# Expert layers of a graph network: bias rows and gates move to the slots, and results are added in DRAM

## The edit

The selector products and their bf16 parts go. GpSimd gathers for each slot a 128x1024 tile with the expert's up bias in every place, and a 128x256 one with the down bias, by indirect DMAs with the slot's expert as index. VectorE adds the up bias to the product in PSUM and writes to SBUF, from where ScalarE's activation reads; in L2_ffn the gate product of VectorE then reads SBUF too. The gates are carried to the places of the slots by 22 products more per layer (three bf16 parts), ScalarE multiplies the down bias by the gate, and VectorE's copy of the result becomes `result * gate + scaled bias`. The residual is stored to DRAM in the graph layer ahead (11 stores), each slot's rows are added to it there by an accumulating indirect DMA, one after the other, and at the end `resid` is loaded back, with no arithmetic after it but the statistics.

```diff
         def load_results(q, x):
...
+            q.wait_ge(ml[x].acc_stored, 16 + mb[x]["acc_stored"] + 16 * TILES)
             for c, (t0, w_) in enumerate(GROUPS):
-                for which in range(2):
...
-                    q.dma_start(gathered[:, t0:t0 + whole, which, :], y_rows[base_ + t0 * P:base_ + (t0 + whole) * P, :]
...
+                q.dma_start(resid[:, t0:t0 + whole, :],
+                            acc_rows[t0 * P:(t0 + whole) * P, :].rearrange("(t p) n -> p t n", p=P)).then_inc(y_loaded[c], 16)
...
+        def store_resid(q, x):
+
+            for r in range(TILES):
+                q.wait_ge(gs.mixed_taken, gb[x]["mixed_taken"] + r + 1)
+                q.dma_start(acc_rows[r * P:(r + 1) * P, :], resid[:, r, :]).then_inc(ms.acc_stored, 16)
 
         def moe_tensor(pe, x, rows_base):
...
+            pe.wait_ge(s.hot_ready, begun["hot_ready"] + 3)
+            for i in range(2 * TILES):
+                ins = pe.matmul(psum[:, 7, 0:3 * SLOTS], place_hot[:, i, :],
+                                gate_vals[:, i, :, :].rearrange("p c k -> p (c k)"), start=i == 0, stop=i == 2 * TILES - 1)
+            ins.then_inc(s.mapped, 1)
...
             def up(k, parity):
...
-                    pe.matmul(psum[:, c, :], one(sel_rows[:, e, :]), bias_rows24[:, cols], start=False, stop=True).then_inc(
-                        s.h_ready, 1)
...
+                    ins.then_inc(s.h_ready, 1)
...
-                pe.matmul(o, one(sel_rows[:, e, :]), bias_rows24[:, 1024:1024 + D], start=False, stop=True).then_inc(s.y_ready, 1)
...
             def active(k, c):
 
-                a.wait_ge(s.h_ready, begun["h_ready"] + k * 2 + c + 1)
+                a.wait_ge(s.h_biased, begun["h_biased"] + k * 2 + c + 1)
...
+            def scale_bias(k, parity, half):
...
+                a.activation(bias_down[parity][:], bias_down[parity][:], ACT.Copy,
...
         def moe_vector(v, x, inst):
...
+            v.wait_ge(s.gate_step, begun["gate_step"] + GATE_STEPS["split"])
+            for c in range(3):
+                ins = v.tensor_tensor(gate_vals[:, :, c, :], slot_hot[:], each(gate_parts[:, c], SLOTS), ALU.mult)
+            ins.then_inc(s.hot_ready, 1)
...
+            def biased(k, c, at, loads):
+
+                if c == 0:
+                    v.wait_ge(s.up_bias_loaded[at], begun["up_bias"][at] + (loads + 1) * 16)
+                v.wait_ge(s.h_ready, begun["h_ready"] + k * 2 + c + 1)
+                to = c if x == "L1_ffn" else 1 - c
+                v.tensor_tensor(slot_h[:, to * BANK:(to + 1) * BANK], psum[:, c, :],
+                                bias_ring[at][:, c * BANK:(c + 1) * BANK], ALU.add).then_inc(s.h_biased, 1)
...
-                v.tensor_copy(slot_y[:, parity, :], psum[:, 5, 0:D]).then_inc(s.y_kept, 1)
...
+                v.scalar_tensor_tensor(slot_y[:, parity, :], psum[:, 5, 0:D],
+                                       slot_gate[:, k:k + 1] if isinstance(k, int) else slot_gate[:, bass.ds(k, 1)],
+                                       bias_down[parity][:], ALU.mult, ALU.add).then_inc(s.y_kept, 1)
...
+            def step(k, parity, half, at, loads, first=False, last=False):
+
                 if not last:
                     keep_x(k + 1, 1 - parity)
+                biased(k, 0, at, loads)
+                if x == "L1_ffn":
+                    biased(k, 1, at, loads)
+                if not last:
                     up_lo(k + 1, 0, 1 - parity)
                 if x == "L2_ffn":
+                    biased(k, 1, at, loads)
                     gated(k)
                 if not last:
                     up_lo(k + 1, 1, 1 - parity)
...
-                    ins = v.scalar_tensor_tensor(resid[0:r_, t, :], gathered[0:r_, t, 0, :], gate[0:r_, t, 0:1],
-                                                 resid[0:r_, t, :], ALU.mult, ALU.add)
...
-                ins = v.tensor_tensor(resid[:, t0:t0 + whole, :], resid[:, t0:t0 + whole, :],
-                                      gathered[:, t0:t0 + whole, 1, :], ALU.add)
...
                     row_stats(v, t)
 
         def moe_pool(p, x):
...
             def store(k, parity):
-                p.indirect_dma_start(y_rows, bass.IndirectOffsetOnAxis(target_row[:, k:k + 1], 0),
-                                     slot_y[:, parity, :], None).then_inc(s.y_stored[parity], 16)
...
+                if k == 0:
+                    p.wait_ge(s.acc_stored, 16 + begun["acc_stored"] + 16 * TILES)
+                else:
+                    p.wait_ge(s.y_stored[1 - parity], begun["by_parity"][1 - parity] + 16 * ((k - 1) // 2 + 1))
+                p.indirect_dma_start(acc_rows, bass.IndirectOffsetOnAxis(target_row[:, k:k + 1], 0),
+                                     slot_y[:, parity, :], None, compute_op=ALU.add).then_inc(s.y_stored[parity], 16)
...
+            def load_up_bias(k):
+
+                p.indirect_dma_start(bias_ring[k % ring], None, d[MOE[x][1]],
+                                     bass.IndirectOffsetOnAxis(slot_expert[:, k:k + 1].bitcast(U32), 0)).then_inc(
+                    s.up_bias_loaded[k % ring], 16)
...
             for k in range(SLOTS):
...
                 if k + 3 < SLOTS:
                     p.wait_ge(s.x_turned, begun["x_turned"] + k + 2)
                     load(k + 3, (k + 3) % 2)
+                if k + ring < SLOTS:
+                    p.wait_ge(s.h_biased, begun["h_biased"] + 2 * k + 2)
+                    load_up_bias(k + ring)
                 p.wait_ge(s.y_kept, begun["y_kept"] + k + 1)
                 store(k, k % 2)
+                if k + 2 < SLOTS:
+                    load_down_bias(k + 2, k % 2)
```

More of the change, by code:

```diff
@@ L115, in build @@
         first, second = choice[:, 0], choice[:, 1]
-        expert_pick = keep("expert_pick", [P, E])
-        gate = keep("gate", [P, TILES, 2])
+        gate = keep("gate", [P, 2, TILES])
+        slot_gate = keep("slot_gate", [P, SLOTS])
+        spare_lane = keep("spare_lane", [P, 1])
         rank_down = keep("rank_down", [P, TILES, E])
@@ L450, in build @@
             r_loaded = sem("moe_r_loaded")
-            b_spread = sem("moe_b_spread")
+            x_loaded = [sem(f"moe_x_loaded{i}") for i in range(2)]
+            y_stored = [sem(f"moe_y_stored{i}") for i in range(2)]
+            up_bias_loaded = [sem(f"moe_up_bias_loaded{i}") for i in range(4)]
+            down_bias_loaded = [sem(f"moe_down_bias_loaded{i}") for i in range(2)]
             item_ready = sem("moe_item_ready")
@@ L481, in build @@
             y_kept = sem("moe_y_kept")
-            y_scaled = sem("moe_y_scaled")
+            down_bias_scaled = sem("moe_down_bias_scaled")
+            gate_step = sem("moe_gate_step")
+            acc_stored = sem("moe_acc_stored")
         for x in moe_layers:
[L484 to L487, removed]
+            ml[x] = ms
         if moe_layers:
             y_loaded = [sem(f"y_loaded{i}") for i in range(NG)]
-            b_loaded = sem("b_loaded")
-            b_split = sem("b_split")
-            b_placed = sem("b_placed")
         class zs:
@@ L1420, in load_router @@
                     s.r_loaded, 16)
[L1422 to L1443, removed]
         def load_up(q, x, e):
@@ L1454, in build @@
                     "L2_ffn": min(E, (k_at - shared_at) // (4 * UP)) if "L2_gnn" in stages else 0}
[L1456 to L1465, removed]
         def store_rows(q, x, rows_base):
@@ L1537, in turn_x @@
                     pe.wait_ge(s.xt_lo, begun["xt_lo"] + k)
-                pe.wait_ge(s.x_loaded[parity], (half + 1) * 16)
+                pe.wait_ge(s.x_loaded[parity], begun["by_parity"][parity] + (half + 1) * 16)
                 for kb in range(KD):
@@ L1576, in down_ @@
                 for b in range(split, HB):
-                    pe.matmul(o, ht_rest[:, (b - split) * P:(b - split + 1) * P], one(down[x][:, e, b, :]), start=b == 0, stop=False)
-                pe.matmul(o, one(sel_rows[:, e, :]), bias_rows24[:, 1024:1024 + D], start=False, stop=True).then_inc(s.y_ready, 1)
+                    ins = pe.matmul(o, ht_rest[:, (b - split) * P:(b - split + 1) * P], one(down[x][:, e, b, :]), start=b == 0,
+                                    stop=b == HB - 1)
+                ins.then_inc(s.y_ready, 1)
             def step(k, parity, half, last=False):
@@ L1656, in keep_h, with step @@
                 a.copy(ht_rest[:], psum[:, 2 + NH_, :]).then_inc(s.ht_kept, 1)
-            def step(k, parity, first=False, last=False):
+            def scale_bias(k, parity, half):
+                a.wait_ge(s.down_bias_loaded[parity], begun["by_parity"][parity] + (half + 1) * 16)
+                if isinstance(k, int) and k == 0:
+                    a.wait_ge(s.gate_step, begun["gate_step"] + GATE_STEPS["in_slots"])
+                a.activation(bias_down[parity][:], bias_down[parity][:], ACT.Copy,
+                             scale=slot_gate[:, k:k + 1] if isinstance(k, int) else slot_gate[:, bass.ds(k, 1)]).then_inc(
+                    s.down_bias_scaled, 1)
```

(114 more changed lines are left out.)

79 lines of the change are left out of this document (39 added, 40 removed).

## The computation

```python
def _L1_ffn_ref(x, Wr, br, W1, b1, W2, b2):      # F = 1024, E = 8, K = 2
    logits = t @ Wr + br
    gates = jax.nn.softmax(logits, axis=-1)
    top_vals, top_idx = jax.lax.top_k(gates, K)
    top_vals = top_vals / top_vals.sum(axis=-1, keepdims=True)
    ...
    for e in range(E):
        h = jax.nn.relu(t @ W1[e] + b1[e])
        y = h @ W2[e] + b2[e]
        out = out + combine[:, e:e + 1] * y

def _L2_ffn_ref(x, Wg, Wgu, bgu, Wd, bd):        # D_HIDDEN = 512
    ...
    gu = jnp.einsum('nd,edh->enh', xf, Wgu) + bgu[:, None, :]
    g, u = jnp.split(gu, 2, axis=-1)
    h = jax.nn.silu(g) * u
    eo = jnp.einsum('enh,ehd->end', h, Wd) + bd[:, None, :]
    out = jnp.einsum('end,ne->nd', eo, comb)
```

## The kernel as it stood

| what | before |
|---|---|
| median of 3 runs | 1305.48 us |
| the profiled execution | 1303.41 us, span 1301.7 us |
| granted TensorE clock in both slot loops | 1.00 of full speed |
| 300 to 470 us (slots of L1_ffn): PE, DVE, ACT, POOL busy | 170.0, 110.6, 118.3, 48.2 us of 170 |
| 650 to 808 us (slots of L2_ffn): PE, DVE, ACT, POOL busy | 156.1, 101.0, 91.0, 51.5 us of 158 |
| period of a slot, from the starts of its down products (346.30, 353.88; 722.57, 728.38, 734.12 us) | 7.58 us in L1_ffn, 5.8 us in L2_ffn |
| scatter of a slot's results, POOL busy / issue to landing | 0.99 / 2.4 us (median of 58) |
| gather of a slot's rows, issue to landing | 3.1 us (median of 58) |
| loads of 512 KB of results, issue to landing | 5.7 us (median of 8) |

### Its profile

One profiled execution on the slowest core, in us unless ns is written; L12 is line 12 of the kernel. 1 busy time (PEld: TensorE's weight loads), 2 busy tenths in 40 slices (PEclk: granted clock), 3 DMA queues, 4 the chain that ended last, 5 costly groups with the idle time before them and its releaser, 6 DMA issues.

```text
span 1301.7 us, 20236 instructions
## 1 busy us (share of the span) xinstructions
PE 1101.3 (85%) x6536; PEld 952.8 (73%) x6568; DVE 792.3 (61%) x1746; ACT 557.3 (43%) x911; POOL 336.0 (26%) x286
## 2 busy tenths in 40 slices
PE   6669997399999964897599998499989995888998
PEld 4548997288888853897377776389978994778886
DVE  8876565666666638674666664744554676554443
ACT  1134333276777633772355563343333343443110
POOL 2141331122332212540133332013302233061011
PEclk9869998599999985897699999699999997889999
DMA  8503833611111122605211111422114212041010
GB/s 292 185 3 117 306 105 104 224 33 32 32 38 34 32 78 88 255 22 184 74 49 44 44 46 54 154 68 78 43 65 160 83 35 101 1 122 32 25 33 29
DMA packets 58330, 114.14 MB, mean 88 GB/s; under 512 B 8919, under 2 KB 40069, under 8 KB 57493
## 3 DMA queue, kind: packets, MB, share of 16 engines
q1 hardware_dynamic: 47764, 90.58, 20.3%
q0 software_dynamic: 7648, 19.77, 4.8%
q10 hardware_dynamic: 2848, 2.88, 0.6%
HBM read 91.26 MB, written 21.95 MB: 87 GB/s over the span
## 4 chain that ended last, share of the span: by engine, by line
PE 61%; issue 16%; DVE 9%; DMA 5%; POOL 4%; ACT 2%; SPq 1%; POOLq 0%; another core or an unknown queue 0%; DVEq 0%; ACTq 0%
PE psum L571 14%; PE psum L573 13%; PE psum L572 13%; PE psum L1577 7%; PE psum L750 3%; PE psum L1560 3%; POOL probs L1068 3%; PE psum L1175 2%; DMA x_rows<-normed 2%; PE psum L1553 1%; DVE normed L595 1%; PE psum L1540 1%; POOL sorted_rows L2410 1%; DVE stats L578 1%; PE psum L622 1%
## 5 line engine op out<-in xcount | busy, mean ns | idle before, releaser
L1797 DVE TENSOR_TENSOR w_up_lo<-expert_w,w_up_hi 128x1024 fp32r<-128x1024 f32 x116 | 142.0, 1225 | 82.0 <-ACT w_up_hi L1627 78.2
L968 DVE TENSOR_TENSOR pt_lo<-psum,pt_hi 128x512 fp32r<-128x512 f32 x132 | 81.1, 641 | 138.3 <-ACT pt_hi L861 138.3
L1068 POOL TENSOR_TENSOR probs<-probs,adj_rows 128x1354 f32<-128x1354 f32 x33 | 96.0, 2908 | 250.7 <-ACT probs L831 250.7
L571 PE MATMUL psum<-values_hi,pt_hi 128*128 128x256 f32 x484 | 142.7, 295 | 12.7 <-DVE pt_lo L968 12.6
L861 ACT CAST pt_hi<-psum 128x512 fp32r<-128x512 f32 x132 | 68.7, 551 | 183.3 <-PE psum L750 175.4
L1627 ACT CAST w_up_hi<-expert_w 128x1024 fp32r x116 | 121.3, 1048 | 42.0 <-DVE target_row L1787 26.7
L573 PE MATMUL psum<-values_hi,pt_lo 128*128 128x256 f32 x484 | 137.8, 285 | 0.0
L572 PE MATMUL psum<-values_lo,pt_hi 128*128 128x256 f32 x484 | 137.4, 284 | 0.0
L1886 POOL DMA_INDIRECT y_rows<-slot_y,target_row x58 | 57.3, 988 | 270.7 <-DVE slot_y L1824 270.7
L1577 PE MATMUL psum<-expert_w,ht_rest 128*128 x464 | 110.4, 381 | 0.8 <-ACT ht_rest L1656 0.8
L571 PE MATMUL psum<-w_up_hi,xt_hi 128*128 128x512 f32 x232 | 108.9, 469 | 1.5 <-issue 1.1
(11 more groups left out here) (409 smaller groups left out, 2834.6 us busy)
## 6 DMA issues: line engine op xcount, KB each, us to landing
adj_rows<-in_adj SPq DMA_DIRECT2D x30, 677.0 KB, 4.6
expert_w<-in_L_ffn_W SPq DMA_DIRECT2D x16, 1024.0 KB, 10.5
expert_w<-in_L_ffn_Wgu SPq DMA_DIRECT2D x8, 1024.0 KB, 8.4
adj_t_rows<-in_adj_t SPq DMA_DIRECT2D x10, 677.0 KB, 8.0
gathered<-y_rows SPq DMA_DIRECT2D x8, 512.0 KB, 5.7
expert_w<-in_L_ffn_Wd SPq DMA_DIRECT2D x8, 512.0 KB, 10.2
routed_raw<-in_f_routed_out SPq DMA_DIRECT2D x4, 1024.0 KB, 9.1
mask_dram<-mask_bias SPq DMA_DIRECT2D x10, 338.5 KB, 6.3
```

What stands on the lines that cost most here:

```text
L571: eng.matmul(o, lhs[0], rhs[0], start=start, stop=False)
L968: v.tensor_tensor(pt_lo[:, n_ % NPT, 0:w_ * P], psum[:, turn_bank(x, n_), 0:w_ * P], pt_hi[:, n_ % NPT, 0:w_ * P].bitcast(F32), ALU.subtra ...
L1068: ins = p.tensor_tensor(probs[:, r % NPROB, 0:N], probs[:, r % NPROB, 0:N], adj_rows[:, r % NADJ, :], ALU.mult)
L1797: v.tensor_tensor(up_lo_of[x][parity][:, :, cols], up_w[:, e, :, cols].rearrange("p o k n -> p (o k) n"), up_hi_of[x][parity][:, :, cols]. ...
```

## Measured

Run time went up by 2.0%.

The changed kernel takes 1333.34 us (median of 4 runs, 1326.33 to 1333.72) against 1305.81 us (median of 4); the ratio is 1.0201, with a 95% interval of 1.0165 to 1.0237. Its profiled execution has a span of 1331.2 us, 29.5 us more than before.

A forecast was written before the change was run, and what follows sets the result against it. TensorE was taken to bound both slot loops; -13 (L1_ffn), -2 (L2_ffn), -16 (ends), +5 (gate products, residual stores) and -1 (biases) gave about -27, rounded to -23 for unseen waits: 1282 us, range 1262 to 1310 us.

The forecast's parts named there:

- the slots of L2_ffn, put at 2 us less: L2_ffn slot loop: VectorE's passes and TensorE's turning take 5.7 us against 5.8 now, so only 2 us are won.
- TensorE would be relieved of 0.58 us per slot: Both slot loops: three selector products leave each slot, 0.58 us per slot, 34 us over 58 slots if nothing else binds.
- L1_ffn would gain 0.45 us of it: L1_ffn slots: 0.45 us won per slot, 13 us, with VectorE and ScalarE nearly filling a slot that could shrink to 7.0.
- put at 6.6 us of such a slot: L1_ffn slots: VectorE, with two added passes of 0.69 us each, works some 6.6 us of a slot.
- a ring through VectorE's two adds of 5.7 us: L2_ffn slots: adds, weights' low part, gate product, then turning h and x and next first bank: 5.7 us against 5.8.
- The ends would gain 16 us: Ends of both layers: half the loads and statistics alone save about 8 us each, 16 in all, slower last store included.
- Products for the gates and the residual's stores would cost 5 us: Products carrying the gates, and residual stores beside the weight loads: about 5 us more together.
- the biases no longer split give back 1: Start of the kernel: not splitting the biases gives back 1 us.
- The strongest way to be slower: Serial accumulating stores, four indirect DMAs per slot on GpSimd: at 7 us L2_ffn loses 35 us, kernel near 1328 us.
- The chance of 0.21 for a slower kernel: Whole kernel: chance 0.21 of being slower, against 0.74 faster and 0.05 the same.

The follow-up runs named there:

- the first four: Changed kernel, L2_ffn only: down bias gather behind rows, 1302.27 us; rows' gather ahead of store, 1302.67; no bias gathers in loop, 1297.74; store without adding, 1308.84.

## Looking back

### Why the prediction was wrong

**The main cause.** 1282 us was forecast and 1333.3 measured: the slots of L2_ffn, put at 2 us less, took 51.9 us more. In L2_ffn, GpSimd makes its indirect DMAs in program order, and the gather of the rows that TensorE turns at the start of its next slot stands behind the store of a result. Before, that way was 1.0 us of store, 0.3 us of hand-over and 3.1 us of gather: about 4.4 us from the start of the store, 0.7 us less than TensorE left it. The change put two things into it: adding to DRAM made the store 1.62 us, and the gather of the down bias added 1.46 + 0.30 us. From the start of the store to the landed rows it is then 6.6 us, TensorE waits some 2 us for rows in every second slot, and the slots of L2_ffn took 231.0 us instead of 179.2. Moving only the down bias gather behind the gather of rows brought them to 207.8 us and the kernel back to 0.9993 of the time before. With no bias gathers in the loop (later slots then add bias rows that are not theirs) they took 200.8 us; with the gather of rows also put ahead of the store, 185.5 us and the kernel 1285.4 us, one run each. Between these two nothing else differs: VectorE's adds and the accumulating stores are in both. So the place in GpSimd's order is shown to cost these 15.3 us. With it and the bias gathers out of the way, the rest of the change costs 6.3 us of loop.

Both parts of the change load this way, and their prices nearly add up. With the bias part undone (selector products back, no bias gathers or adds), the accumulating store made the loop 202.7 us, 23.5 more than before, and the kernel 1.0077 of the time before. With a plain store and all bias gathers (one run) it was 208.9 us, 29.7 more. Both together cost 51.9 us.

How long a gather takes to make is not fixed: the down bias gather took 1.46 us in every second slot and 1.0 us in the others. The long makings go together with VectorE's passes, as the last section says, so the adds may take part in the loss by way of GpSimd. That was not tested.

**Part of the price is the clock.** TensorE's granted clock from 650 to 800 us was 1.00 before and 0.90 after: after a wait of some 2 us for rows it fell from 2.4 to 1.2 GHz (0.50 from 705 to 707 us) and some eight products stood 0.43 us apart instead of 0.23. An estimate for two slots, from the rows of the changed kernel (9 such pairs in 140 us): 2.15 us of waits for rows, 0.94 us of waits for the gate product, 8 x 0.20 = 1.6 us of clock, less 2 x 0.58 us of selector products gone, is 3.5 us; the stores from first to last show 15.1 us for two slots instead of 11.5. In the six experiments the clock of these slots was 0.99 to 1.00, so what the first four gained on the changed kernel is the shorter waits and the clock together.

Point by point:

- TensorE would be relieved of 0.58 us per slot, and L1_ffn would gain 0.45 us of it, 13 us in all. Right: 7.04 us a slot instead of 7.58, the loop 11.3 us shorter. VectorE, put at 6.6 us of such a slot, worked 6.1 (139.2 of 160 us busy); the figures it was drawn from, 110.6 of 170 us and two adds of 0.69 us, give 6.3. In L1_ffn TensorE waited for rows only 3 times, 2.0 us in all.
- L2_ffn would win "nearly nothing", 2 us, because of a ring through VectorE's two adds of 5.7 us. This is the step that failed. The ring was there and mis-sized by little: with GpSimd's way out of it a slot takes 6.1 us. But the way through GpSimd, from the result over the store to the rows, was put at nothing in the sum, without a reason, and it made the loop 51.9 us longer. The trace of before shows its links (store 0.99 us, gather landing after 3.1 us, order in the program); GpSimd's busy share, 51.5 of 158 us, doesn't.
- The ends would gain 16 us. Right: 7.6 and 9.0 us.
- Products for the gates and the residual's stores would cost 5 us, and the biases no longer split give back 1. Too much: the first gather of L1_ffn is 4.3 us later, but the stage ahead of L2_ffn is 3.7 us shorter, 0.6 us in all against 4 (-2.4 to 2.0 us in five more traces with the same code there).
- The strongest way to be slower was said to be stores that go one after another, with L2_ffn losing 35 us at 7 us a slot, near 1328 us. The measured 1333 us is near it, in part by luck: the engine was right, the link was not: GpSimd waited for the store before in 2 of 58 stores (4.5 us in all), for a result in 43 and for neither in 13. The chance of 0.21 for a slower kernel could have been larger from the rows of before alone: four makings of 1.0 us with 0.3 us between are 5.2 us of a slot of 5.8, little room for a store or a gather that takes longer.

What stays open: with the down bias gather moved behind the rows, the loop remained at 207.8 us. There ScalarE waited 13.0 us for down biases, and its weight copies stand behind that wait; that this closes the next ring was argued from the waits, not tested by itself. With the gather of rows put ahead of the store and all bias gathers kept, GpSimd's own making fills the slot (6.85 us of makings and hand-overs, slots 6.8 to 7.0 us apart).

### What to carry to other kernels

An engine that makes indirect DMAs in order is a link in a ring as soon as a gather stands behind a store that waits for a result: add up the makings, hand-overs and the landing from the result to the next need, and hold that against the slot, however low the engine's busy share is. A load that depends on nothing new belongs ahead of the wait, not behind it. When a change shortens the bottleneck engine's slot and adds to such a way at once, the room shrinks from both sides: here 0.7 us of room met 2.4 us more on the way.

### What the runs showed of the hardware

- Making an accumulating store of 128 rows took GpSimd 1.62 us, a plain one of the same rows 0.99 us (the same kernel but for the accumulation).
- Of 367 gathers that GpSimd made from 640 to 800 us in the eight traces, 104 took longer than 1.2 us to make (up to 1.98), most others 0.94 to 1.1. In all 104, VectorE changed from the low part of the weights to its next pass over `slot_h` (an add or the gate product) while the gather was being made, and 102 ended 0.03 to 0.28 us after that pass; of the other 263 only 19 met such a change, all within their first 0.3 us. An accumulating store just ahead is not what they share: with the plain store, 17 gathers of rows behind a bias gather were among them. That VectorE's passes hold up the making is suggested by this, not tested.
- Gathers of 128 times the same row of 4 KB landed after 4.5 to 4.9 us (medians of the three groups), those of 128 KB of rows after 3.1 us, as before the change, though the DMA share in the slots of L2_ffn had risen from 0.15 to 0.51: the traffic didn't slow the rows.
- The Trainium skill, page "DMA: Bandwidth & Descriptors", section "Anatomy of one DMA — SWDGE (gpsimd) path", calls the making of descriptors small and variable and puts most of a fixed 2 us on the write's receipt. This trace agrees that it varies, but it was not small here: 0.94 to 2.0 us of making per DMA, one after another, lay on the way that set the slot.
- The Trainium skill, page "Perfetto Trace Analysis", section "DMA Instruction — SWDGE (GPSIMD)", says that the profiled end of such an instruction is the end of making descriptors and not of the transfer. The trace agrees: 1.62 us of making, and the store lands 3.9 us after its issue (median of 58).
